# Rounding the feed forward's activations to four bits with the intermediate sum in bf16

### What does this kernel compute?

```python
def _L1_ffn_ref(x, w_gating, w_linear):
    def _qdot(x, w, out_dtype=BF16):
        return jnp.dot(x.astype(E4M3), w.astype(E4M3), preferred_element_type=out_dtype)
    ff_gate = _qdot(x, w_gating[0])          # 256 -> 1024
    gate_value = jax.nn.gelu(ff_gate)
    ff1 = _qdot(x, w_gating[1])              # 256 -> 1024
    activations = gate_value * ff1
    outputs = _qdot(activations, w_linear)   # 1024 -> 256
    return outputs
...
x = _layernorm(x + _L1_ffn_ref(x, L1_ffn_w_gating, L1_ffn_w_linear), axis=-1)
```

### What does the change do?

The sum `af` becomes bf16 instead of f32, and the multiplier that makes the shifter goes from 1.5 x 2^20 to 1.5 x 2^4 (a bf16 value has eight significant bits, an f32 value 24; either way the addition leaves four bits of `ab`). Instructions, their order and their waits are the same.

```diff
 E4M3_BIG, E4M3_LEAST = 1.5 * 2.0 ** 20, 2.0 ** -6
+E4M3_BIG_BF16 = 1.5 * 2.0 ** 4
...
         am = sb("am", [P, T], BF16)
-        af = sb("af", [P, T])
+        af = sb("af", [P, T], BF16)
         a8 = sb("a8", [P, FC, T], BF16)
...
                 chain(nc.vector.tensor_scalar(am[:, :].bitcast(U16), ab[:, r, :].bitcast(U16), 0x7F80, None, ALU.bitwise_and))
-                chain(nc.vector.tensor_scalar(am[:, :], am[:, :], E4M3_LEAST, E4M3_BIG, ALU.max, ALU.mult))
+                chain(nc.vector.tensor_scalar(am[:, :], am[:, :], E4M3_LEAST, E4M3_BIG_BF16, ALU.max, ALU.mult))
                 chain(nc.vector.tensor_tensor(out=af[:, :], in0=ab[:, r, :], in1=am[:, :], op=ALU.add))
                 nc.vector.tensor_tensor(out=a8[:, hc, :], in0=af[:, :], in1=am[:, :], op=ALU.subtract).then_inc(s_a8, 1)
```

### What did one profiled run look like?

One profiled execution on the slowest core, in us unless ns is written; L12 is line 12 of the kernel. 1 busy time (PEld: TensorE's weight loads), 2 busy tenths in 40 slices (PEclk: granted clock), 3 DMA queues, 4 the chain that ended last, 5 costly groups with the idle time before them and its releaser, 6 DMA issues. The chain is left out here.

```text
span 920.1 us, 14746 instructions
## 1 busy us (share of the span) xinstructions
PE 709.8 (77%) x4979; PEld 416.1 (45%) x4979; DVE 721.7 (78%) x1562; ACT 463.1 (50%) x538; POOL 324.4 (35%) x232
## 2 busy tenths in 40 slices
PE   5999998656777767677677757999999987949653
PEld 4677766542333333233233326565555553626312
DVE  2868779867999999899899953687685879646396
ACT  5233140546888888788888861323231321213471
POOL 4002302302777877677767773000000020210002
PEclk9999898787887897878788867899997988979786
DMA  7200003102555565555545552500000000000001
GB/s 202 72 25 1 1 1 88 27 1 43 107 105 103 104 110 103 98 102 105 104 92 103 103 93 100 187 1 0 1 0 1 0 1 1 0 1 0 1 0 46
DMA packets 153559, 51.37 MB, mean 56 GB/s; under 512 B 137662, under 2 KB 152602, under 8 KB 153498
## 3 DMA queue, kind: packets, MB, share of 16 engines
q1 hardware_dynamic: 152954, 50.11, 25.5%
q10 hardware_dynamic: 544, 0.52, 0.2%
HBM read 16.01 MB, written 1.05 MB: 19 GB/s over the span
## 5 line engine op out<-in xcount | busy, mean ns | idle before, releaser
L1238 DVE TENSOR_SCALAR_CACHE_REDUCE att_sc<-att_pS 128x1024 f32<-128x1024 f32 x256 | 310.1, 1216 | 5.1 <-ACT att_pr L1295 2.3
L1295 ACT ACTIVATE att_pr<-att_sc,att_nb,sq_all 128x2048 uint8<-128x2048 f32 x128 | 268.0, 2094 | 52.8 <-DVE att_nb L1250 52.8
L1176 POOL CAST att_pt<-att_pk 128x2048 bf16<-128x2048 uint8 x128 | 242.4, 1896 | 115.9 <-DMA att_pk<-att_pr 113.3
L1198 PE MATMUL att_pS<-kT,qT 128*128 128x512 bf16 x512 | 192.9, 467 | 94.3 <-DVE att_sc L1238 85.8
L1198 PEld LDWEIGHTS att_pS<-kT,qT 128*128 (+1 forms) x512 | 30.8, 101 | 183.6 <-issue 124.5
L1209 PEld LDWEIGHTS att_pO<-V,att_pt 128*128 128x128 bf16 x2048 | 75.7, 101 | 53.5 <-issue 27.5
L1486 POOL TENSOR_SCALAR rstd<-mv 128x2 f32<-128x2 f32 (+1 forms) x26 | 6.3, 243 | 259.4 <-DVE mv L1478 259.4
L1209 PE MATMUL att_pO<-V,att_pt 128*128 128x16 bf16 x2048 | 73.5, 172 | 8.7 <-POOL att_pt L1176 8.7
L1744 ACT ACTIVATE moe_h<-moe_pU,bcol 128x512 f32<-128x512 f32 x32 | 22.0, 688 | 98.9 <-PE moe_pU L1640 98.9
L1640 PE MATMUL moe_pU<-moe_xT,wup 128*128 128x512 f32 x128 | 64.2, 628 | 0.0
L1813 DVE SCALAR_TENSOR_TENSOR moe_az<-moe_pZ,bcol,moe_h 128x512 f32<-128x512 f32 x32 | 24.0, 749 | 30.7 <-ACT moe_tz L1760 30.5
(11 more groups left out here) (302 smaller groups left out, 1210.8 us busy)
## 6 DMA issues: line engine op xcount, KB each, us to landing
wdn<-in_ctx SPq DMA_DIRECT2D x4, 512.0 KB, 4.3
att_pk<-att_pr SPq DMA_TRANSPOSE x128, 3.1
ffn_wf<-in_L_ffn_w_gating SPq DMA_DIRECT2D x2, 1024.0 KB, 6.0
mem<-in_ctx SPq DMA_DIRECT2D x4, 512.0 KB, 9.3
ffn_wf<-in_L_ffn_w_linear SPq DMA_DIRECT2D x1, 1024.0 KB, 9.5
out<-X SPq DMA_DIRECT2D x4, 256.0 KB, 2.1
X<-in_x SPq DMA_DIRECT2D x1, 768.0 KB, 8.5
wup<-in_L_ffn_Wup SPq DMA_DIRECT2D x2, 384.0 KB
```

The costliest lines, as they stand in the source:

```text
L1176: nc.gpsimd.tensor_copy(pt[:, r, :].rearrange("p (j b q) -> p j b q", b=2, q=P), pk[:, r, :, :].bitcast(U8).rearrange("p j (q b) -> p j b ...
L1198: last = nc.tensor.matmul(pS[:, half, n * 512:(n + 1) * 512], qT[:, h, bass.ds((2 * i + c) * P, P)], kT[:, h // 2, k0:k0 + 512], start=Tru ...
L1238: nc.vector.tensor_scalar(sc[:, r, half * HK:(half + 1) * HK], pS[:, half, :], 1.0, None, ALU.mult, ALU.max, accum_out=mx[:, r, half:half ...
L1295: nc.scalar.activation(pr[:, r, :], sc[:, r, :], ACT.Exp, bias=nb[:, r:r + 1], scale=sq[:, bass.ds(gu, 1)], accum_out=den[:, c, h:h + 1]). ...
```

### How fast was the old version?

| what | value |
|---|---|
| time, median of 3 runs | 922.24 us (921.21 to 922.51) |
| profiled execution: its own time / its span | 922.26 us / 920.1 us |
| VectorE busy, whole span | 721.7 us (78%) |
| TensorE busy, whole span | 709.8 us (77%) |
| ScalarE busy, whole span | 463.1 us (50%) |
| feed forward: first VectorE instruction to last `a8` | 871.25 to 903.70 us |
| granted TensorE clock, 875 to 890 us (share of full) | 1.00 |
| granted TensorE clock, 890 to 895 us | 0.56 |
| granted TensorE clock, 895 to 905 us | 0.50 |
| granted TensorE clock, 905 to 910 us | 0.73 |

### What did the forecast say?

The prediction took VectorE's rounds in the feed forward's hidden loop to bound the kernel. Eight rounds, each 1.083 us shorter, save 8.7 us: 922.2 - 8.7 = 913.5 us, between 911.6 and 914.9.

### Did it help?

The kernel now needs 0.94% less time.

The kernel takes 913.50 us (median of 6 runs, 911.51 to 914.73) against 922.34 us before (6 runs, 920.72 to 923.15). The ratio is 0.9906, with a 95% interval of 0.9891 to 0.9920: 0.9% faster, or 8.7 us. The profiled execution took 912.57 us, its span is 910.8 us.

The account below looks back on a forecast made before the run.

Parts of the forecast that it names:

- the loop's term: Feed forward's hidden loop: add and subtraction at the product's 684 ns save 1083 ns a round, 8.7 us over eight rounds.
- its lead over ScalarE by a hair: Hidden loop: VectorE's round falls from 4.04 to 2.96 us, just above ScalarE's 2.92 us, so nearly all the gain is kept.
- The sum: Whole kernel: 922.2 us before, less 8.7 us from the hidden loop, gives 913.5 us.
- the 192 ns: Output matmuls behind the loop: time each at the lower clock of 0.50, from 4.81 us for the first 25.
- The prediction's other branch: Output matmuls behind the loop: if the clock were still high, up to 1.8 us more would go.
- The way to a slower kernel: Add and subtraction keep 1.23 us, last 57 output matmuls take 10.9 us against 8.3, giving 925 us; slower had 0.01.

### Why was the prediction right?

The main cause of the outcome: with a bf16 sum, the add into it and the subtraction from it take 693 and 691 ns instead of 1226 and 1225 ns, in each of the eight VectorE rounds, and these rounds are the path. The feed forward's hidden loop went from 32.45 to 23.92 us, 8.53 us less, and the kernel from 922.34 to 913.50 us.

- That VectorE alone sets the pace of the loop was right. Its rounds were 4.04 us with no wait in them, while ScalarE could do one in 2.92 us and in each of its last two rounds waited 1.16 us for VectorE.
- That both instructions would cost what the all-bf16 product of the same size costs (684 ns) was right to within 9 ns. The two came out at 693 and 691, so the loop's term, put at 8.7 us, measured 8.53, and the instructions account for it: 8 x (1226 + 1225 - 693 - 691) = 8.54 us. With one of the two instructions in bf16 alone, either way round, that one ran at 691 to 692 ns and the other at 1224 to 1225, and the loop lost 4.29 us. So the halves add up, and one f32 operand, read or written, is enough to keep the longer time.
- On such rates the Trainium skill, "VectorE: DVE Perf Modes", section "What auto-detection actually checks", says that an operation with two tensor inputs gets its two-elements-a-cycle form only if every tensor is 16-bit and dense; the traces of this case agree, at 691 to 693 ns against 1224 to 1226 ns. The same page, in its section on the TRN2 errata, gives (N + 151) / 0.96 ns for an f32 tensor-tensor add, an estimate of 1224 ns for N = 1024; the trace has 1225 for the form with one f32 operand. With half the element count in it, the estimate for bf16 is 691 ns, against 691 to 693 ns measured.
- That the smaller multiplier costs and brings nothing was right: alone, with the sum left in f32, it gave a ratio of 0.9998 (0.9982 to 1.0013).
- That VectorE would keep its lead over ScalarE by a hair was right, and so no gain was lost: rounds of 2.98 us against 2.92. With one more VectorE instruction of 0.46 us taken out of each round, VectorE waited for ScalarE and the loop shortened by only 0.93 us, not by 8 x 0.46 = 3.7 us.
- That the output matmuls would start at the lower clock again was right: it had fallen to 0.50 by 892 us, and they started at 894.30. The sum put nothing for the stretch behind the loop, which was right only roughly: the first 25 took 5.01 us instead of 4.81, because the clock came back about 0.4 us later after their start, and the stretch came out 0.16 us longer.
- The prediction read 4.81 us for those 25, 192 ns each, as their rate at the lower clock. That was wrong. The clock was back between 907 and 908 us (0.66 in that stretch), so the last of them, up to 908.56, ran at the upper level. With only the add in bf16, where the lower clock lasted until about the last 0.3 us of them, the same 25 took 5.41 us, 216 ns each. The forecast sum doesn't use the 192 ns, so it stood.
- The prediction's other branch was up to 1.8 us more gain if the clock were still up. It didn't come about. With one more VectorE instruction taken out, the clock was still at its upper level (1.00 from 892 to 893 us) when the output matmuls started at 893.02, but it fell right then (0.52 from 893 to 894), and the 25 took 4.57 us, 0.24 us less than before. A clock that is up when they start isn't enough, then; what one that stays up would give is not shown by any run.
- The way to a slower kernel needed the add and the subtraction to keep their 1.23 us, and the lower clock to last through all 57 output matmuls still to do behind the loop. Neither happened: they took 693 and 691 ns, and the clock was back between 898 and 899 us. Its price used the 192 ns; at 216 ns the 57 would take 12.3 us instead of 10.9 and the kernel about 926 us instead of 925 (an estimate).

The predicted gain was 8.7 us. The loop and the stretch behind it together gave 8.37 in the two profiled executions, and the ratio of the times gives 8.7 us (7.4 to 10.1). That the difference of the medians, 8.84 us, is so close is luck in part: the part ahead of the loop, which the change doesn't touch, differed by 0.93 us between the two profiled executions, and the six timed runs of the kernel after alone lie between 911.51 and 914.73 us.

### What carries over to other kernels?

Look for tensor-tensor instructions on VectorE with a single f32 operand among 16-bit ones: that one operand cost 0.53 us per instruction of 128x1024 elements here, whether read or written, and a neighbour with the same shape and all operands in bf16 shows in the same profile what it would cost. Before counting the gain, compare the new round with the next engine's: here 2.98 us stood against 2.92, and a further 0.46 us taken off VectorE's round was worth 0.07 in every round but the last. Rounding by adding and taking off a large number works in a 16-bit sum as well, provided the number is made for the sum's own significant bits: here 1.5 x 2^4 in place of 1.5 x 2^20.

### What did the runs show of the hardware?

- Two VectorE instructions of which the second doesn't wait for the first overlap a little, with an f32 operand and without. The product of the next round started 0.09 us before the end of the subtraction with an f32 input (kernel before: 878.21 + 1.23 against 879.35), and 0.08 us before the end of the all-bf16 one (kernel after: 878.65 + 0.69 against 879.26).
- A shorter loop doesn't make for a warm TensorE behind it, and the length of the tail isn't a constant. The first 25 output matmuls took 4.57, 4.81, 5.01 and 5.41 us in four kernels that differ only on VectorE (one instruction less, before, after, only the add in bf16), and the stretch behind the loop was 16.14, 16.40, 16.56 and 16.94 us long. What differs is how long after the first of these matmuls the clock is back at its upper level: between 3 and 4 us in the first, between 5 and 6 us in the last. That is 0.8 us, a tenth of the effect of this change. It isn't mere scatter: where the loop has the length of another kernel's, the 25 matmuls do too (4.82 us with the multiplier alone changed against 4.81 before, 5.42 us with only the subtraction in bf16 against 5.41 with only the add). There is one trace of each kernel, and what sets the moment of the clock's return isn't shown.
